# A one-core adaLN block (linear attention and an 8-expert MoE): unrolled program, new order of work on every engine, attention tail as one product

## The edit

The hardware loop is gone: every step is written out, with constants as wait values. Many waits that the fixed order had made needless, or that a batch's data need, are now given operation by operation. The pieces are called in another order on every engine. A batch's routing now lies in the step of its second LayerNorm, and there are four steps of overlap instead of five; the experts of batch b+1 start in step b.

The attention tail is computed otherwise. Before, the state (128 x 128, block diagonal) was scaled, masked, given its bias and had its row means taken off (`s1`, `s2`, `s3`), then multiplied with qT (one product of 512 columns), squared and copied out, summed by four products with a column of ones, and projected by four products. Now the masked state multiplies a pair of matrices, the gated output weight with the centring folded in and the centring matrix itself (one product of 256 columns), ScalarE scales the result, and qT is multiplied with either half (four products of 128 columns each): one half gives the centred attention output, of which only the square is used, the other the projected output. VectorE sums the squares with a reduction, and the v bias is added to v as VectorE takes it from PSUM, which ScalarE did before. The small copies of the modulation columns on GpSimd are gone.

```diff
-        def run(eng, step, after={}):
-            for b in (-4, -3, -2, -1, 0):
-                step(b, b % 2)
-                if b in after:
-                    after[b]()
-            with eng.Fori(1, N_FULL - 2, 2) as i:
-                step(i, 1)
-                step(i + 1, 0)
-            for b in range(N_FULL - 1, NB + 1):
-                step(b, b % 2)
...
+            def store_out(n):
+                sp.wait_ge(s["out_ready"], n + 1)
+                sp.dma_start(out_v[n], x_all[:, n, :, :]).then_inc(s["stored"], DMA)
+            def store_gates(n):
+                sp.wait_ge(s["gateT_ready"], n + 1)
+                for j in range(PARTS):
+                    w(sp, f"part{j}_{n % 2}", DMA * (n // 2))
+                for t in range(T):
+                    sp.dma_start(route_scratch[n % 2, :, t * P:(t + 1) * P], gateT[t * 4 * NE:t * 4 * NE + NE, n % 2, :]).then_inc(s["row_stored"], DMA)
+            def spread_gates(n):
+                sp.wait_ge(s["row_stored"], T * DMA * (n + 1))
+                for e in (max(mine(0)), max(ON_POOL)):
+                    w(sp, *weighed(n - 2, e))
+                for j in range(PARTS):
+                    es = slice(j * NE // PARTS, (j + 1) * NE // PARTS)
+                    sp.dma_start(gate_bc[:, n % 2, es, :].rearrange("p e n -> p (e n)"),
+                                 route_scratch[n % 2, es, :].rearrange("(a e) n -> a (e n)", a=1).to_broadcast([P, NE // PARTS * NTOK])
+                                 ).then_inc(s[f"part{j}_{n % 2}"], DMA)
...
                 pool.tensor_tensor(rstd1[:, :], ve1[:, :], neg_half[:, :], ALU.pow).then_inc(s["rstd1_ready"], 1)
-            def mod_A(n):
-                pool.tensor_copy(modA[:, :], modT[:, n, 0:2]).then_inc(s["modA_ready"], 1)
-            def mod_B(n, par):
-                w(pool, "h2hi_ready", n - 1)
-                pool.tensor_copy(modB[:, par, :], modT[:, n, 2:4]).then_inc(s["modB_ready"], 1)
             def gated_const(n):
+                w(pool, "xn1_ready", T * (n + 1))
                 pool.tensor_tensor(x_all[:, n, :, :], x_all[:, n, :, :],
                                    gates[:, n, 1, :].unsqueeze(1).to_broadcast([P, T, P]), ALU.add).then_inc(s["xg_ready"], 1)
-                pool.tensor_tensor(wog[:, :], wo_gain[:, :], gates[:, n, 0, :], ALU.mult).then_inc(s["wog_ready"], 1)
...
-            def gateT_evac(n, par):
+            def sw_evac(n):
+                act.wait_ge(s["sw_done"], n + 1)
+                act.wait_ge(s["kinv_ready"], n + 1)
+                w(act, "cen_done", n)
+                w(act, "proj_done", n)
+                act.activation(sw[:, :, :].rearrange("p a c -> p (a c)"), pSW, ACT.Copy, scale=kinv[:, 0:1]).then_inc(s["sw_ready"], 1)
+            def out_square(n):
+                act.wait_ge(s["cen_done"], n + 1)
+                w(act, "ssum_done", n)
+                act.activation(sq[:, :, :].rearrange("p t c -> p (t c)"), pQT, ACT.Square).then_inc(s["sq_ready"], 1)
...
-            def step(b, par):
-                Y, M, B, A2, A1, L = (has(b, k) for k in range(-1, 5))
-                nxt = (par + 1) % 2
-                if M:
-                    gelu(b, 0)
-                if A1:
+            def step(b):
+                if has(b + 1):
+                    ln2_apply(b + 1)
+                if has(b):
+                    gelu(b, 5)
+                if has(b + 2):
+                    exp_k(b + 2)
+                if b == -1:
+                    expert_parts()
+                if has(b + 1):
+                    h2_evac(b + 1)
+                if has(b + 2):
+                    exp_q(b + 2)
+                    ek_evac(b + 2)
+                if has(b + 3):
+                    ln1_apply(b + 3)
+                if has(b + 1):
+                    exp_router(b + 1)
+                if has(b):
+                    gelu(b, 6)
+                if has(b + 2):
+                    sw_evac(b + 2)
+                    qT_evac(b + 2)
+                if has(b + 1):
+                    gateT_evac(b + 1)
+                if has(b):
+                    gelu(b, 7)
+                if has(b + 2):
+                    out_square(b + 2)
+                if b == -3:
+                    modulation_here()
+                if has(b + 3):
                     h_evac(b + 3)
-                if M:
-                    gelu(b, 1)
-                if B:
-                    h2_evac(b + 1, nxt)
-                if M:
-                    gelu(b, 2)
-                    gelu(b, 3)
-                if A2:
-                    outT_evac(b + 2)
-                if A1:
-                    exp_k(b + 3)
-                if B:
-                    exp_router(b + 1)
-                if A1:
-                    exp_q(b + 3)
-                if M:
-                    gelu(b, 4)
-                if L:
-                    ln1_apply(b + 4)
-                if M:
-                    gelu(b, 5)
-                if A1:
-                    v_evac(b + 3)
-                if B:
-                    gateT_evac(b + 1, nxt)
-                if M:
-                    gelu(b, 6)
-                    gelu(b, 7)
-                if A1:
-                    ek_evac(b + 3)
-                    qT_evac(b + 3)
-                if A2:
-                    ln2_apply(b + 2)
-            run(act, step, after={-4: expert_parts})
+                if has(b + 1):
+                    gelu(b + 1, 0)
+                    gelu(b + 1, 1)
+                    gelu(b + 1, 2)
+                    gelu(b + 1, 3)
+                    gelu(b + 1, 4)
+            for b in range(-3, NB):
+                step(b)
...
@@ -594,28 +623,27 @@
                 pe.wait_ge(s["ek_ready"], n + 1)
                 w(pe, "x1_ready", T * n)
                 for t in range(T):
-                    i = mm(pS, ek[:, t, :], v_sb[:, t, :], start=(t == 0), stop=(t == T - 1))
+                    i = mm(pS, v_sb[:, t, :], ek[:, t, :], start=(t == 0), stop=(t == T - 1))
                 i.then_inc(s["state_done"], 1)
-            def attend(n):
-                pe.wait_ge(s["s_ready"], n + 1)
+            def state_weights(n):
+                pe.wait_ge(s["s2T_ready"], n + 1)
+                pe.wait_ge(s["wog_ready"], n + 1)
+                mm(pSW, s2T[:, :], sw_rhs[:, :, :].rearrange("p a c -> p (a c)"), start=True, stop=True).then_inc(s["sw_done"], 1)
+            def attend_centred(n):
+                pe.wait_ge(s["sw_ready"], n + 1)
                 pe.wait_ge(s["qT_ready"], n + 1)
-                mm(pC[:, :], s3[:, :], qT[:, :], start=True, stop=True).then_inc(s["out_done"], 1)
-            def ssq(n):
-                pe.wait_ge(s["sq_ready"], n + 1)
-                w(pe, "lg_ready", n)
-                w(pe, "top_done", T * n)
-                for t in range(T):
-                    i = mm(pSSQ[:, t:t + 1], sq[:, t * P:(t + 1) * P], ones_col[:, :], start=True, stop=True)
-                i.then_inc(s["ssq_done"], 1)
-            def project(n):
-                pe.wait_ge(s["outT_ready"], n + 1)
-                pe.wait_ge(s["wog_ready"], n + 1)
-                for t in range(T):
-                    i = mm(pC[:, t * P:(t + 1) * P], outT[:, t * P:(t + 1) * P], wog[:, :], start=True, stop=True)
-                i.then_inc(s["wo_done"], 1)
+                for t in range(T):
+                    i = mm(pQT[:, t * P:(t + 1) * P], qT[:, t * P:(t + 1) * P], sw[:, 1, :], start=True, stop=True)
+                i.then_inc(s["cen_done"], 1)
+            def attend_project(n):
+                pe.wait_ge(s["sw_ready"], n + 1)
+                pe.wait_ge(s["qT_ready"], n + 1)
+                for t in range(T):
+                    i = mm(pC[:, t * P:(t + 1) * P], qT[:, t * P:(t + 1) * P], sw[:, 0, :], start=True, stop=True)
+                i.then_inc(s["proj_done"], 1)
             def h2T(n):
...
-            def step(b, par):
-                Y, M, B, A2, A1, L = (has(b, k) for k in range(-1, 5))
-                nxt = (par + 1) % 2
-                if M:
-                    hidden(b, par, 0)
-                if A1:
+            def step(b):
+                if has(b + 2):
+                    state(b + 2)
+                if has(b):
+                    combine(b, 3)
+                    combine(b, 4)
+                if has(b + 2):
+                    state_weights(b + 2)
+                    q_turn(b + 2)
+                if has(b + 1):
+                    gate_turn(b + 1)
+                if has(b):
+                    combine(b, 5)
+                if has(b + 2):
+                    attend_centred(b + 2)
+                if has(b + 3):
                     hT(b + 3)
-                if A2:
-                    state(b + 2)
-                if M:
-                    hidden(b, par, 1)
-                if Y:
-                    combine(b - 1, nxt, 5)
-                if B:
-                    h2T(b + 1)
-                if M:
-                    hidden(b, par, 2)
-                if Y:
```

(270 more changed lines are left out.)

234 lines of the change are left out of this document (107 added, 127 removed).

## The program it belongs to

```python
mod = (_silu(L0_c) @ L0_wmod).reshape(16, 6, 1, -1)
sa, ca, ga, sb, cb, gb = (mod[:, i] for i in range(6))      # ga, gb: sign kept, magnitude at least 0.25
h = _layernorm(x) * (1 + ca) + sa
x = x + ga * attn(h)
h = _layernorm(x) * (1 + cb) + sb
x = x + gb * moe(h)

def attn(x):                                # x: 16 x 512 x 128; 16 heads of 8
    q, k, v = split(x @ Wq.T + bq), split(x @ Wk.T + bk), split(x @ Wv.T + bv)
    q = softmax(q, axis=-1)                 # within each head's 8 entries
    k = softmax(k, axis=-2)                 # over the 512 tokens
    state = einsum('bhnd,bhne->bhde', k, v) # 8 x 8 for each head
    out = merge_heads(einsum('bhnd,bhde->bhne', q, state))
    mu, var = out.mean(-1), out.var(-1)
    out = (out - mu) * rsqrt(var + 1e-5) * ln_g + ln_b
    return out @ Wo.T + bo

def moe(x):                                 # 8 experts 128 -> 128 -> 128, top 2 of 8 for each token
    p = softmax(x @ router_w); top_p, top_e = top_k(p, 2)
    return sum over the two of top_p * (gelu(x @ w_in[e] + b_in[e]) @ w_out[e] + b_out[e])
```

## The kernel as it stood

| what | before |
| --- | --- |
| median of 3 runs | 421.15 us |
| the profiled execution's own time | 418.89 us |
| its span | 417.1 us |
| PE, matmul | 366.1 us busy (88%), 2500 instructions |
| PEld, weight load | 328.1 us (79%) |
| DVE (VectorE) | 313.2 us (75%), 1138 instructions |
| ACT (ScalarE) | 289.1 us (69%), 518 instructions |
| POOL (GpSimd) | 218.7 us (52%), 221 instructions |
| DMA | 47.57 MB, mean 114 GB/s |
| chain of waits | PE 38%, DVE 25%, issue 13%, POOL 6%, ACT 5%, DMA 1% |

### Its profile

One profiled execution on the slowest core, in us unless ns is written; L12 is line 12 of the kernel. 1 busy time (PEld: TensorE's weight loads), 2 busy tenths in 40 slices (PEclk: granted clock), 3 DMA queues, 4 the chain that ended last, 5 costly groups with the idle time before them and its releaser, 6 DMA issues.

```text
span 417.1 us, 8595 instructions
## 1 busy us (share of the span) xinstructions
PE 366.1 (88%) x2500; PEld 328.1 (79%) x2500; DVE 313.2 (75%) x1138; ACT 289.1 (69%) x518; POOL 218.7 (52%) x221
## 2 busy tenths in 40 slices
PE   4445776999898989898998989898999999999895
PEld 3334575898897888797987988888888989889785
DVE  3587764988878896979788887979698877774641
ACT  3444547795868778686959678687859597786541
POOL 2431604465556647374655656473755564664441
PEclk9969558999999999999999999999999999999999
DMA  6523006051151506060422406060603224244160
GB/s 199 178 113 126 2 2 227 2 187 70 37 219 29 201 27 226 25 228 25 173 80 73 180 16 212 26 227 25 225 28 126 103 62 170 71 159 155 77 228 25
DMA packets 18795, 47.57 MB, mean 114 GB/s; under 512 B 2571, under 2 KB 6102, under 8 KB 18518
## 3 DMA queue, kind: packets, MB, share of 16 engines
q1 hardware_dynamic: 18576, 46.90, 31.9%
q10 hardware_dynamic: 198, 0.41, 0.3%
HBM read 42.82 MB, written 4.48 MB: 113 GB/s over the span
## 4 chain that ended last, share of the span: by engine, by line
PE 38%; DVE 25%; issue 13%; POOL 6%; ACT 5%; DMA 1%; DVEq 1%; POOLq 1%; ACTq 0%; SPq 0%
PE pY L654 14%; PE pH L643 4%; PE pH L645 4%; PE pH L644 3%; DVE top L901 3%; ACT L477 3%; POOL h_lo L355 2%; ACT u L477 2%; DVE qs L827 2%; DVE qmax L823 2%; DVE yg L942 2%; PE pC L597 2%; DVE v L937 2%; POOL x_all L330 2%; DVE qs L818 2%
## 5 line engine op out<-in xcount | busy, mean ns | idle before, releaser
L654 PEld LDWEIGHTS pY<-wout,v 128*128 128x128 f32 x1024 | 127.8, 191 | 7.6
L654 PE MATMUL pY<-wout,v 128*128 128x128 f32 x1024 | 129.5, 275 | 0.0
L477 ACT ACTIVATE u<-pH,cols 128x512 f32<-128x512 f32 x128 | 87.2, 685 | 35.4 <-PE pH L645 35.2
L347 POOL TENSOR_TENSOR v<-u,gate_bc 128x512 f32<-128x512 f32 x48 | 66.5, 1386 | 47.0 <-ACT u L477 34.4
L937 DVE TENSOR_TENSOR v<-u,gate_bc 128x512 f32<-128x512 f32 x80 | 59.0, 739 | 24.0 <-ACT u L477 10.1
L643 PE MATMUL pH<-h_hi,win_hi 128*128 128x512 f32 x128 | 59.2, 462 | 16.9 <-ACT u L477 16.9
L645 PE MATMUL pH<-h_lo,win_hi 128*128 128x512 f32 x128 | 50.7, 396 | 0.0
L644 PE MATMUL pH<-h_hi,win_lo 128*128 128x512 f32 x128 | 50.4, 394 | 0.0
L337 POOL TENSOR_TENSOR rstd_o<-ve_o,neg_half 128x4 f32<-128x4 f32 x16 | 16.3, 1017 | 52.5 <-DVE ve_o L861 49.4
L355 POOL TENSOR_TENSOR h_lo<-h,h_hi 128x512 fp32r<-128x512 f32 x16 | 22.5, 1408 | 37.9 <-ACT h_hi L418 37.9
L643 PEld LDWEIGHTS pH<-h_hi,win_hi 128*128 128x128 f32 x128 | 24.4, 191 | 20.4 <-ACT u L477 19.6
(11 more groups left out here) (153 smaller groups left out, 860.0 us busy)
## 6 DMA issues: line engine op xcount, KB each, us to landing
gate_bc<-route_scratch SPq DMA_DIRECT2D x64, 512.0 KB, 5.5
x_all<-in_L_attn_x SPq DMA_DIRECT2D x16, 256.0 KB, 6.2
out<-x_all SPq DMA_DIRECT2D x16, 256.0 KB, 2.0
gates<-gate_scratch SPq DMA_DIRECT2D x1, 2048.0 KB, 7.3
gb_bc<-gb_scratch SPq DMA_DIRECT2D x1, 1024.0 KB, 4.6
route_scratch<-gateT SPq DMA_DIRECT2D x64, 4.0 KB
win<-in_L_ffn_w_in SPq DMA_DIRECT2D x1, 512.0 KB, 5.2
wout<-in_L_ffn_w_out SPq DMA_DIRECT2D x1, 512.0 KB, 6.4
```

What stands on the lines that cost most here:

```text
L347: pool.tensor_tensor(v[:, e % U, :], u[:, e % U, :], gate_bc[:, par, e, :], ALU.mult).then_inc(s["vp_done"], 1)
L477: act.activation(u[:, e % U, :], pH[:, e % 2, :], ACT.Gelu_apprx_tanh, bias=cols[:, e:e + 1]).then_inc(s["gelu_done"], 1)
L654: i = mm(pY[:, t * P:(t + 1) * P], v[:, e % U, t * P:(t + 1) * P], wout[:, e, :], start=False, stop=(e == NE - 1), skip_group_check=True)
```

## Expected

The prediction took TensorE to bound the steady part. From 421 us it subtracted 4 (work), 11 (GELU idle), 6 (start) and 2 (end), giving 398, then added 3 for new waits: 401 us, range 386 to 415.

## Timing with the edit

Change in run time: -4.7%.

| what | before | after |
| --- | --- | --- |
| median | 421.38 us (4 runs) | 400.95 us (4 runs, 400.12 to 402.57) |
| ratio | | 0.953, 95% interval 0.950 to 0.957 |
| the profiled execution's own time, its span | 418.89, 417.1 us | 400.12, 398.1 us |
| PE busy | 366.1 us (88%) | 360.4 us (91%) |
| DVE busy | 313.2 us (75%) | 324.8 us (82%) |

A forecast was written before the change was run, and what follows sets the result against it.

The forecast's parts named there:

- TensorE's work falls by 4 us: Attention tail on TensorE: 51.1 us of products removed, 35.6 and 11.5 us added, so 4 us less work.
- TensorE bounds the steady part, its idle time there is its wait for ScalarE's GELU, and 11 us of it come back: From 80 to 360 us: TensorE idles 15.3 us, nearly all awaiting a GELU; new order and constant waits return 11 us.
- 3 us are lost to waits that the new order makes: Allowance added to the summed time for new waits made by the new order: 3 us.
- A shorter start saves 6 us: First 80 us: one pipeline step less before the first expert saves about 6 of TensorE's 29.6 idle us.
- An earlier routing returns 2 us at the end: Last 57 us: TensorE idles for 6 us, of which an earlier routing should return 2.
- VectorE has room for two more passes: VectorE gains two 512-column passes, about 0.69 us a batch, loses four small state operations, and stays below TensorE's load.
- On the other side, VectorE or the gates' way through DRAM holds TensorE for 2 us more in each of 16 steps, about 428 us: Each step: VectorE's ordered list or the gates' DRAM way ends last; start unimproved; slower by over 1% had chance 0.09.

The follow-up runs named there:

- best of three placings: Kernel after with the old attention tail, q normed before the state operations, squares summed later, routing gates made before the state operations: 414.82 us.
- both moves: Kernel before with the next batch's modulated h taken earlier and combinations 2 and 3 ahead of expert 6's hidden layer: 425.13 us, ratio 1.014.

## Looking back

### Why the prediction was right in its total and wrong in its largest term

**The main cause.** In the placings that were run, the gain needs the new order of work and the new attention tail together. The four cells, each order with each tail (the new order also has the loop written out):

| | old order | new order |
| --- | --- | --- |
| old tail | 421.4 us | 414.8 us (best of three placings; 427.7 and 443.6 in the others) |
| new tail | 437.8 us (one placing) | 401.0 us |

Writing out the loop alone gave 419.6 us. The new tail by itself made the kernel 17 us slower; the new order by itself made it 6 us faster at best; both make it 20 us faster. With its best placing of the old tail, the new order brought the first finished batch (the first yg) from 97.7 to 82.9 us but left the steady step, the time from one finished batch to the next, at 22.9 us (23.05 before) and lengthened the last five batches from 84.4 to 96.1 us. The new tail then took the step to 22.1 us, 8.5 us over ten steps, brought the first batch to 78.6 us and the end to 94.1 us: 14.8 us in all in the profiled executions, 14 between the medians. Whether the step got shorter by TensorE's smaller work or by VectorE's shorter waits (20.2 of 280 us for the column sums with the old tail, 16.3 for the turned gates and the squares with the new) is not shown. The first of these is 0.4 us a step by the tail's products. The old tail was tried in the new order only with VectorE taking v out of PSUM, as in the kernel after. A placing is one choice among many, so the cells say what these orders gave, not the best that each tail allows.

**Prediction: 401 us, range 386 to 415; measured 400.95 us.** Its terms:

- *TensorE's work falls by 4 us.* Right in sign, and too small: the tail's products took 44.7 us instead of 51.1, so 6.4 us. The estimate for the 256-column product was 11.5 us and it took 10.8; the two 128-column products took 33.9 us, not 35.6.
- *TensorE bounds the steady part, its idle time there is its wait for ScalarE's GELU, and 11 us of it come back.* This step failed in its reason. In the kernel after the GELU wait, 14.6 us from 80 to 360 us, is gone, but TensorE's idle time fell only from 15.3 to 8.3 us, since 8.4 us of waits for the gates and for h2, the experts' modulated input, are new. Above all the wait was no cause: with two combinations moved ahead of the waiting product in the kernel before and nothing else changed, it fell to 4.3 us and TensorE's idle time to the same 8.3 us, while the step went from 23.05 to 22.9 us and the time was 422.6 us against 421.5. The step is held elsewhere, and TensorE's gap was mostly slack. What holds it in the kernel before is open: with h, the modulated input of the attention, taken early, VectorE's wait for the k product halved (15.5 to 7.3 us of 260), but the kernel took 426.9 us, and with both moves 425.1. What shortened the step was the new tail in the new order (22.9 to 22.1 us), which my sum counted only as work of TensorE.
- *3 us are lost to waits that the new order makes.* Too few; 8.4 us were measured. Net of them the steady part was forecast to give 8 us of idle time and gave 7.0, as the whole wait of 14.6 us went and not 11: two misses that nearly cancel, which is luck.
- *A shorter start saves 6 us.* Right in size: TensorE's idle time in the first 80 us fell from 29.6 to 23.1 us. It is the order's: with the old tail in the new order it was 21.2 us. The granted clock there rose from 0.81 to 0.91: before, it was at the lower level (0.50, 1.2 GHz) from 40 to 60 us, after ten in which TensorE was busy for 5.4, and after the change its lowest stretch of 10 us is 0.66. The Trainium skill, in "TensorE: Matmul & The Clock Gate", Part 1, says that the gate sets the clock by how busy the array has been, and this trace agrees only in part: the low stretch follows one in which TensorE worked about half the time, but so does the stretch from 10 to 20 us, after ten with 4.5 us of work, and its granted clock is 1.00. How much of the earlier first batch the clock gave is not shown.
- *An earlier routing returns 2 us at the end.* Wrong, and small: TensorE is idle for 6.8 us of the last 57 against 6.0.
- *VectorE has room for two more passes.* True in the kernel after, where even a third of 0.68 us was free (401.5 us). In the old order it seems false: with the whole new tail, of which these passes are part, the time was 437.8 us with VectorE at 78% busy (203.4 of 260 us), and its wait for the k product, which these passes come ahead of, doubled from 15.5 to 30.3 us. A busy share says nothing about where in a list the work falls.
- *On the other side, VectorE or the gates' way through DRAM holds TensorE for 2 us more in each of 16 steps, about 428 us.* It did not happen: TensorE waited for the gates 4.8 us from 80 to 360 us, 0.4 us at most each time. The figure does not add up either: 401 us and 32 us, with the 6 us of the start lost, are 439.

The forecast was 4 + 11 + 6 + 2 - 3 = 20 us. In the same terms the traces give 5.7 us of TensorE's busy time, 7.0 us of idle time in the middle 280 us, 6.5 at the start and -0.1 in the rest (6.1 us idle in the last 38 against 6.0 in the last 57), 19.1 in all. They must add up to the difference of the spans, as busy and idle time fill the span. The sum came out, and it is no evidence for the reason given for its largest term.

The Trainium skill, in "Perfetto Trace Analysis", Optimization Strategy, advises to find the gaps of the engine that is being optimised and what they wait for, and to make that come sooner. The run with the filled GELU wait agrees only in part: closing most of the largest gap of the busiest engine left the time where it was (422.6 against 421.5 us). The same page, Identifying the Most-Contended Engine, warns that TensorE's busy share is no measure of how near its peak it is; the runs agree, with 271.7 us busy of 280 in the execution with the filled wait, of 425.8 us, and in that of the kernel after, of 400.1 us.

### What to carry to other kernels

In a software pipeline whose engines each work through a fixed list, a gap on the busiest engine is not yet a cause: fill it with work that is already there, in one line, before counting it as a gain. Count added or saved work by the place in the list where it falls, between which wait and which release, and not by the engine's busy share; the same smaller tail cost 17 us in one order and saved 14 us in another. Order and arithmetic have to be changed and judged together, and one port of an old part into a new order (443.6, 427.7, 414.8 us) is no measure of that part.

### What the runs showed of the hardware

VectorE's smallest operations can take as long as GpSimd's of 512 columns. All sixteen of one kind in the kernel after, duration in ns as minimum, median and maximum:

```profile
L848 DVE TENSOR_TENSOR kshift<-cols,kbmax x16: 159/1194/1199, 18.8 to 347.3; 128x1 f32<-128x1 f32 x16
```

One number a partition takes 0.16 us when GpSimd is idle and 1.19 us beside its additions of 512 columns, which take 1.27 us. A scalar addition of 128x128 took 0.29 us in all sixteen batches before and, in the run with the early h and both moves, 1.13 us beside them. A PSUM reduction of 128x512 took 0.68 to 0.69 us in every kernel, also where it ran beside them. The Trainium skill, in "SBUF — State Buffer", Who interferes with whom, says that VectorE and GpSimd share a second port pair as an exclusive lock, taken by copies and scalar operations in a two-port mode and, against GpSimd's reads, by operations with two SBUF inputs, and not by reductions. The rows agree with each of these. What the runs add is that such a stall is room as well as cost: a pass of 0.68 us put ahead of a stalled copy cost nothing, since the copy got 0.5 us shorter, and an edit that moved GpSimd's work beside two VectorE operations raised them from 0.41 and 0.29 us to 0.86 and 0.96 in the mean, and the kernel was slower, 426.9 against 420.5 us.
